# A perceiver layer on eight cores: gate and up in two passes, and the rounding of the weight pieces dealt out anew

### Which function is being tuned?

```python
x = x + autocorrelation_attention(layernorm(x), ctx[:, :64])   # Wk, Wq, Wv, Wo; 16 heads, 4 lags kept of 64
qkv = layernorm(x) @ W_qkv + b_qkv                             # x here 64 x 512
q = q / norm(q); k = k / norm(k)
x = x + (q * sum(k * v, over tokens)) @ W_out + b_out
# FFN, 512 -> 1408 -> 512; fp4(.) works on blocks of 16 along the last axis:
#   scale = max(max|block| / 6, 1e-12); block / scale is rounded to the grid 0, .5, 1, 1.5, 2, 3, 4, 6; times scale
t = fp4(layernorm(x))
h = silu(t @ fp4(w_gate).T) * (t @ fp4(w_up).T)
x = x + fp4(h) @ fp4(w_down).T
```

### What does the change do?

Rounding goes over to TensorE for twelve pieces (kinds P, Q, O): ScalarE writes minus the piece into PSUM (L) and the bend in bf16 (A), GpSimd (kind Q, eight pieces) or ScalarE (P, O) adds GRID (B), TensorE adds and subtracts the bend by products with plus and minus the identity (M), and the scaling W reads PSUM on VectorE (P, Q) or, after a copy by ScalarE (O), on GpSimd. Four pieces (K) keep S and T on GpSimd, one (D) on VectorE. Gate and up become two passes over 96 and 80 of each 176 columns, made of pieces 0 to 5 and of pieces 6 to 10. The second and third layernorm subtract only the mean; the scale goes into other operands (into the bias row of qkv, rk and the scale of the tokens' blocks). x, ctx and two tables come in one transfer, most zeros products are gone, eight banks of PSUM serve all, and all lists are in a new order.

```diff
-DOWN = [(0, 0), (0, 1), (0, 2), (0, 3), (1, 0), (1, 1), (1, 2), (1, 3), (0, 4), (1, 4), None]
-HCHUNKS = [(0, 3), (3, 1)]
+DOWN = [(0, 0), (0, 1), (0, 2), (1, 0), (1, 1), (1, 2), (0, 3), (0, 4), (1, 3), (1, 4), None]
+PARTS = [(0, 96), (96, 80)]
...
-POOL_ROUND = (2, 5, 8, 12)
+KINDS = "PQQQOQQQKPKQOKQDK"
+NON_D = [u for u in range(NU) if KINDS[u] != "D"]
+SLOTS = (5, 3, 1)
 LOADS = """
-    piece0 x early ctx rows piece1 wk late wq piece2 piece3 wv piece4 wo piece5 piece6 wkk piece7 wqq piece8 wvv
-    piece9 wout piece10 piece11 piece12 piece13 piece14 piece15 piece16
+    piece0 piece1 first rows piece2 late piece3 piece4 piece5 piece6 wk piece7 piece8 wq piece9 wv piece10 piece11
+    wo piece12 piece13 wkk wqq wvv piece14 wout piece15 piece16
 """
...
 PE_ORDER = """
-    fill108@0 ctx@0 pair0@1 y0@2 fill204@3 k@3 xdft@4 ks@0 fill302@1 q@1 fill403@3 corr@3 v@0 fill504@4 wT@4
-    ab@1 ot0@3 ot1 y1 fill601@0 pair1@0 fill705@4 xT@4 y2 kk@1 qq@3 vv@0 qT@4 norm@2 fill805@1 kvT@1 fill902@3
-    z@3 fill1004@0 pair2@0 fill1110@4 xq0@4 xq1@2 gu0@0 gu1@1 gu2@2 gu3@3 t0@4 fill1201@2 t1@2 fill1306@1 t2@1
-    hT0@0 t3@4 dn0@3 dn1 t4@2 t5@1 t6@0 t7@4 dn2 dn3 t8@2 t9@1 hT1@0 t10@4 dn4 dn5
+    prime ctx@1 pair0@0 M0 M1 fill104@1 biask@2 biasq@1 M2 k xdft@2 ks@0 M3 q M4 biasv@2 corr@1 M5 v wT@0 ab@1 M6
+    ot0@0 ot1 y0@2 y1 pair1@1 M7 xT@1 M9 y2 sdT@0 kk@1 qq@0 M11 norm@1 vv@2 qT@0 kvT@2 t0@0 z@1 M12 pair2@2 t1@0
+    fill212@2 t2@2 t3@1 xq0@0 xq1@2 M14 gu0 gu1 t4@0 t5@5 hT0@7 t6@6 t7@0 t8@7 dn0@5 dn1 dn2 hT1@4 t9@6 t10@0 dn3
+    dn4 dn5
 """
...
 ACT_ORDER = """
-    ctx A0 sd0 warmexp xn k A1 ks xdft lags A2 B2 v exp warmsqrt wT A3 ot sd1 A4 xT x0 A5 B5 kk sq0 A6 qq sq1 qT
-    root A7 A8 B8 sd2 warmsilu A9 x1 a0 A10 xq0 xq1 A11 A12 B12 A13 g0 g1 t0 t1 a1 A14 t2 hT0 t3 A15 t4 t5 t6
-    A16 t7 a2 t8 t9 hT1 t10
+    L0@1 A0 B0 A1 L1@0 sd0 ctx eye warmexp A2 L2@1 L3@0 A3 A4 xn k B4 xdft ks A5 L4@1 A6 L5@0 O4 lags exp L6@1 A7 wT
+    v warmsqrt A8 B8 ot A9 L7@0 B9 L9@1 xT sd1 x0 A10 sdT A11 B10 kk sq0 L11@0 qq sq1 root qT A12 L12@1 B12 t0 O12
+    sd2 t1 a0@1 x1 A13 t2 t3 A14 L14@0 xq0 B13 xq1 A15@0 warmsilu g0 A16 B16 a1@2 g1 t4 hT0 t5 t6 t7 a2@2 hT1 t8 t9
+    t10
 """
 DVE_ORDER = """
-    R0 statsa0 statsa1 C0 V0 lna0 lna1 lna2 R1 C1 V1 S0 lna3 lna4 lna5 lna6 T0 S1 R2 C2 V2 prod0 prod1 spec0
-    spec1 R3 C3 topk0 topk2 V3 topk1 R4 topk3 C4 V4 topk4 topk5 T1 o0 o1 R5 S3 T3 statsb0 C5 statsb1 V5 lnb0
-    lnb1 lnb2 R6 lnb3 lnb4 lnb5 lnb6 S4 T4 C6 V6 R7 R8 C7 V7 R9 kv S6 norm1 norm0 norm2 norm3 norm4 T6 norm5 C8
-    V8 aT S7 T7 z R10 statsc0 statsc1 C9 V9 lnc0 lnc1 R11 C10 lnc3 V10 R12 lnc2 lnc4 lnc5 lnc6 S9 T9 r0 C11 V11
-    c0 v0 n0 R13 s0 d0 m0 S10 T10 C12 V12 C13 V13 R14 R15 C14 V14 R16 S11 T11 S13 T13 C15 V15 u0 u1 r1 c1 v1 n1
-    r2 c2 v2 n2 s1 d1 m1 C16 V16 S14 T14 S15 T15 S16 T16 s2 d2 m2 out
+    R0 C0 V0 R1 C1 V1 statsa0 statsa1 R2 C2 V2 lna0 lna1 R3 C3 R4 C4 V3 lna2 lna3 V4 W0 W1 lna4 lna5 R5 R6 lna6 C5
+    V5 W2 R7 C6 V6 R8 W3 C7 V7 prod0 prod1 spec0 C8 spec1 R9 topk0 topk1 C9 V8 topk2 topk3 topk4 topk5 V9 W5 o0 o1
+    R10 C10 V10 W6 R11 statsb0 statsb1 lnb6 lnb0 lnb1 C11 lnb2 V11 lnb3 lnb4 lnb5 lnb7 R12 C12 W7 W9 R13 V12 norm1
+    norm C13 norm2 norm3 V13 norm4 W11 norm5 kv aT R14 R15 z C14 statsc0 C15 statsc1 R16 lnc6 lnc0 lnc1 r0 V14 c0 v0
+    n0 lnc3 lnc2 C16 lnc4 lnc5 lnc7 s0 d0 m0 V15 V16 W14 S15 T15 u0 r1 c1 v1 n1 s1 d1 m1 u1 r2 c2 v2 n2 s2 d2 m2 out
 """
 POOL_ORDER = """
-    N0 N1 W0 N2 N3 S2 W1 T2 N4 W2 N5 W3 N6 S5 N7 W4 T5 N8 W5 W6 N9 S8 W7 T8 N10 W8 W9 W10 N11 N12 N13 W11 S12
-    T12 N14 W12 N15 W13 W14 N16 W15 W16
+    N0 N1 B1 N2 N3 B2 N4 B3 N5 N6 B5 B6 N7 N8 N9 B7 N10 S8 T8 N11 W4 B11 S10 W8 N12 T10 W10 N13 W12 N14 N15 B14 S13
+    N16 T13 S16 W13 W15 T16 W16
 """
...
+        def shape(u):
+            return vb[:, NON_D.index(u) % NV, 0:piece_width(u)]
+        def written(u):
+            return ("dve_w", numbered("PQ", u)) if KINDS[u] in "PQ" else ("pool_w", numbered("DKOU", u))
+        def bend_ready(u):
+            return ("pool_grid", numbered("QU", u)) if KINDS[u] in "QU" else ("act_grid", numbered("PKO", u))
...
+                    pool.tensor_tensor(blocks(piece(i)), blocks(piece(i)), per_block(rcp[:, i, :], i),
                                        ALU.mult).then_inc(s["pool_norm"], 1)
+                elif st == "B":
+                    pool.wait_ge(s["act_bend_p"], numbered("PKQOU", i))
+                    pool.tensor_scalar(shape(i), shape(i), 1.0, GRID, ALU.mult, ALU.add).then_inc(s["pool_grid"], 1)
...
                 elif st == "W":
-                    if i in POOL_ROUND:
-                        pool.wait_ge(s["pool_round"], by_pool(i))
+                    if KINDS[i] == "K":
+                        pool.wait_ge(s["pool_round"], numbered("K", i))
+                    elif KINDS[i] in "OU":
+                        pool.wait_ge(s["act_out"], numbered("OU", i))
                     else:
-                        pool.wait_ge(s["dve_round"], by_vector(i))
...
+                        pool.wait_ge(s["dve_round"], numbered("D", i))
+                    pool.tensor_tensor(scaled(i), blocks(piece(i)), per_block(scl[:, i, :], i),
                                        ALU.mult).then_inc(s["pool_w"], 1)
...
-                    g, n = HCHUNKS[i]
-                    act.wait_ge(s["pe_gu"], 1)
-                    act.activation(silu[:, hcols(i)].rearrange("p (g n) -> p g n", g=n),
-                                   pool5[:, g:g + n, 0:GW], ACT.Silu).then_inc(s["act_silu"], 1)
+                    act.wait_ge(s["pe_gu"], i + 1)
+                    act.activation(silu[:, hcols(i)].rearrange("p (g n) -> p g n", g=G),
+                                   banks[:, G * i:G * i + G, 0:PARTS[i][1]], ACT.Silu).then_inc(s["act_silu"], 1)
...
+                    act.activation(shape(i), piece(i), ACT.Square, scale=BEND).then_inc(s["act_bend_p"], 1)
                 elif st == "B":
-                    act.wait_ge(ld["late"], 16)
-                    act.wait_ge(s["act_bend_p"], by_pool(i))
-                    act.activation(vb[:, 0:piece_width(i)], vb[:, 0:piece_width(i)], ACT.Identity, bias=grid)\
-                        .then_inc(s["act_grid_p"], 1)
+                    act.wait_ge(s["act_bend_p"], numbered("PKQOU", i))
+                    act.activation(shape(i), shape(i), ACT.Copy, bias=GRID).then_inc(s["act_grid"], 1)
+                elif st == "O":
+                    act.wait_ge(s["pe_round"], numbered("PQOU", i))
+                    act.activation(piece(i), laid(i), ACT.Copy).then_inc(s["act_out"], 1)
+                elif st == "L":
+                    act.wait_ge(s["pool_norm"], i + 1)
+                    before = slot_before[st, i]
+                    if before:
+                        name, value = slot_freed(before)
+                        act.wait_ge(s[name], value)
+                    else:
+                        act.wait_ge(s["pe_prime"], 1)
+                    act.activation(laid(i), piece(i), ACT.Copy, scale=-1.0).then_inc(s["act_lay"], 1)
                 elif st in ("A", "a"):
                     data = piece(i) if st == "A" else tokens_part(i)
...
-                    unshift(data, bend).then_inc(s["dve_round"], 1)
+                    unshift(data, bent("A", i, w)).then_inc(s["dve_round"], 1)
+                elif st == "W":
+                    dve.wait_ge(s["pe_round"], numbered("PQOU", i))
+                    dve.tensor_tensor(scaled(i), blocks(laid(i)), spread(sc, nb, QB),
+                                      ALU.mult).then_inc(s["dve_w"], 1)
...
-                        dve.tensor_scalar(xn[:, :], bank(("y", "z")[n - 1], 0)[:, 0:HALF], means, rs[:, 0:1],
-                                          ALU.subtract, ALU.mult).then_inc(s["dve_xn"], 1)
+                        dve.tensor_scalar(xn[:, :], bank(("y", "z")[n - 1], 0)[:, 0:HALF], means, None,
+                                          ALU.subtract).then_inc(s["dve_xn"], 1)
+                    elif n == 1:
+                        seen(step[st, 5])
+                        dve.wait_ge(ld["late"], 16)
+                        dve.tensor_scalar(sdind[:, :], late_sb[:, C_NIND:C_NIND + NH], rs[:, 0:1], negw[:, 0:1],
+                                          ALU.mult, ALU.mult).then_inc(s["dve_sdind"], 1)
+                    else:
+                        seen(max(step[st, 5], step["c", 0]))
+                        step[st, 7] = mark(dve.tensor_scalar(scl_n, small_x(224, 0)[:, 0:16], rs[:, 0:1], None, ALU.mult))
...
+                elif st == "M":
+                    pe.wait_ge(s["act_eye"], 2)
+                    pe.wait_ge(s["act_lay"], numbered("PQOU", i))
+                    name, value = bend_ready(i)
+                    pe.wait_ge(s[name], value)
+                    for by in (plus, minus):
+                        for j in range(halves(i)):
+                            ins = pe.matmul(laid(i)[:, j * 512:(j + 1) * 512], by[:, :], shape(i)[:, j * 512:(j + 1) * 512],
```

(96 more changed lines are left out.)

293 lines of the change are left out of this document (157 added, 136 removed).

### What did one profiled run look like?

The page is one execution under the profiler, slowest core; times in us unless marked ns, Lnnn a source line. Parts: engine busy times, 40 slices in busy tenths (PEclk is TensorE's granted clock), DMA queues, the critical chain, the costliest instruction groups (busy, mean ns, idle before and its releaser), DMA issues. The chain is left out here.

```text
span 119.5 us, 2045 instructions; the slowest of 8 cores (113.5 to 119.5 us)
## 1 busy us (share of the span) xinstructions
PE 87.3 (73%) x784; PEld 58.6 (49%) x784; DVE 82.2 (69%) x152; ACT 44.4 (37%) x73; POOL 80.7 (67%) x48
## 2 busy tenths in 40 slices
PE   6539999969278839999399620047899968399881
PEld 6437647545174525446275620046455537357550
DVE  0528544994996499921996999989985449967611
ACT  4004346055531048703036261134264044664560
POOL 1060650329479992999279599998999999547700
PEclk9999999985955898559968998555589888859999
DMA  3899999999999999995400200000000000000001
GB/s 125 195 297 301 321 332 351 332 322 347 333 365 317 355 343 328 319 318 144 156 0 9 79 3 0 0 5 0 5 0 5 3 0 0 0 5 0 0 0 44
DMA packets 4333, 18.10 MB, mean 151 GB/s; under 512 B 482, under 2 KB 866, under 8 KB 3298
## 3 DMA queue, kind: packets, MB, share of 16 engines
q1 hardware_dynamic: 4324, 17.98, 46.3%
HBM read 17.85 MB, written 0.13 MB: 150 GB/s over the span
## 5 line engine op out<-in xcount | busy, mean ns | idle before, releaser
L364 POOL TENSOR_TENSOR raw<-raw,rcp 128x1024 f32<-128x1024 f32 (+1 forms) x17 | 31.9, 1880 | 22.9 <-DVE rcp L535 22.9
L382 POOL TENSOR_TENSOR wgu<-raw,scl 128x1024 f32<-128x1024 f32 x11 | 21.7, 1987 | 5.1 <-DVE raw L513 5.1
L503 DVE TENSOR_REDUCE small<-raw 128x64 f32<-128x1024 f32 (+1 forms) x17 | 19.7, 1172 | 4.4 <-DMA raw<-in_w_gate_up 4.4
L509 DVE SCALAR_TENSOR_TENSOR raw<-va,raw 128x1024 f32<-128x1024 f32 (+1 forms) x13 | 15.2, 1172 | 7.6 <-ACT va L472 7.6
L781 PE MATMUL pool<-idle 128*128 128x128 f32 x110 | 19.0, 328 | 1.9 <-POOL lags L360 1.0
L781 PEld LDWEIGHTS pool<-idle 128*128 128x128 f32 x110 | 17.0, 234 | 4.5 <-issue 3.2
L472 ACT ACTIVATE va<-raw 128x1024 f32<-128x1024 f32 (+1 forms) x13 | 12.9, 993 | 10.2 <-DVE raw L513 4.4
L513 DVE SCALAR_TENSOR_TENSOR raw<-va,raw 128x1024 f32<-128x1024 f32 (+1 forms) x13 | 15.3, 1180 | 0.3
L382 POOL TENSOR_TENSOR raw<-raw,scl 128x1024 f32<-128x1024 f32 (+1 forms) x6 | 10.7, 1785 | 4.5 <-DVE raw L513 4.5
L894 PE MATMUL pool<-wgu,xqT 32*64 32x352 f32 x256 | 12.3, 549 | 1.2 <-POOL wgu L382 1.2
L878 PE MATMUL pool<-early_sb,xq 64*32 64x64 f32 x128 | 3.6, 309 | 9.6 <-DVE xq L576 9.6
(11 more groups left out here) (129 smaller groups left out, 111.7 us busy)
## 6 DMA issues: line engine op xcount, KB each, us to landing
raw<-in_w_gate_up SPq DMA_DIRECT2D x11, 512.0 KB, 21.4
raw<-in_w_down SPq DMA_DIRECT2D x5, 512.0 KB, 14.2
w_first<-in_Wk SPq DMA_DIRECT2D x1, 1024.0 KB, 9.6
w_first<-in_Wq SPq DMA_DIRECT2D x1, 1024.0 KB, 12.5
w_first<-in_Wv SPq DMA_DIRECT2D x1, 1024.0 KB, 16.4
wo<-in_Wo SPq DMA_DIRECT2D x1, 1024.0 KB, 20.9
wkk<-in_Wkk SPq DMA_DIRECT2D x1, 1024.0 KB, 24.5
wqq<-in_Wqq SPq DMA_DIRECT2D x1, 1024.0 KB, 25.4
```

The lines of the kernel that those rows point to most:

```text
L364: pool.tensor_tensor(blocks(piece(i)), blocks(piece(i)), per_block(rcp[:, i % NI, :], i), ALU.mult).then_inc(s["pool_norm"], 1)
L382: pool.tensor_tensor(dst, blocks(piece(i)), per_block(scl[:, i % NS, :], i), ALU.mult).then_inc(s["pool_w"], 1)
L503: return mark(dve.tensor_reduce(dst, blocks(data), AX_X, ALU.max, apply_absolute_value=True))
L509: return mark(dve.scalar_tensor_tensor(data, bend, GRID, data, ALU.add, ALU.add))
```

### What were the times without the change?

| | before |
|---|---|
| time, median of 3 (us) | 119.88 (118.93 to 120.05) |
| span of the profiled execution, slowest core (us) | 119.5 (cores 113.5 to 119.5) |
| PE busy (us) | 87.3 |
| VectorE busy (us) | 82.2 |
| GpSimd busy (us) | 80.7 |
| ScalarE busy (us) | 44.4 |
| DMA in 0 to 15, 15 to 30, 30 to 45 us (GB/s) | 247, 338, 344 |
| mean granted TensorE clock of the core | 0.822 |

### What did the forecast say?

It took the attentions' chain alternating with the weight-quantising pipe as the bound, the pipe setting the end (96 to 104 us); the other path, 119.9 less 9 less 4, gave 103 to 107. Forecast 104 us, range 96 to 112.

### Faster or slower?

The edit saved 6.6% of the run time.

| | before | after |
|---|---|---|
| time, median of 5 (us) | 120.05 (118.93 to 120.65) | 112.26 (111.22 to 114.44) |
| ratio after to before | | 0.934, 95% interval 0.922 to 0.945 |
| span of the profiled execution, slowest core (us) | 119.5 | 109.1 (cores 105.2 to 109.1) |
| VectorE, GpSimd, ScalarE, TensorE busy (us) | 82.2, 80.7, 44.4, 87.3 | 73.7, 68.7, 60.4, 81.9 |

The kernel became faster by 6.6%, half of what was forecast (104 us), and the time lies just outside the range of 96 to 112 us.

What follows compares the result with a forecast made beforehand.

Steps and rivals of the forecast that it cites:

- the tail: After gate and up, the second part of h needs about 12 us of short steps to the store, not 21.
- the foreign work and the norm steps around the tokens: Between xn and the first product on quantised tokens, 3 to 4 of 7.9 us go; norm steps ahead of xn go, unsized.
- the late start of the first attention: wk and wq are loaded behind more pieces, so the first attention starts some 5 us later.
- the sum: Whole path: 119.9 less 9 less 4, with a few us more from the first attention's denser order, gives 103 to 107.
- The "few us" for a denser order: In the first attention, a denser order brings a few us more gain, without an exact size.
- a danger: TensorE's and ScalarE's fixed orders let late pieces hold the chain; ten 1.5 us waits and additions over 2.15 us give 123.
- The ten scalings: VectorE gives up twelve pairs of additions (about 28 us) and gets ten scalings, 12 us: 16 us less, near 66.
- The pipe's sum: GpSimd, quantising weight pieces, has 68 to 76 us of work and some 28 us idle: an end at 96 to 104.
- the constant additions: GpSimd gets eight, bounded by its slowest pass, 2.15 us, and half of that: 9 to 17 us.
- the wait for reciprocals: GpSimd's 22.9 us wait for reciprocals that VectorE made late is cut by half.

### Why was the prediction right or wrong?

**The main cause of the gain.** The kernel went from 120.05 to 112.26 us, and the whole gain stands behind the gate and up products: from their end to the last addition the median core took 19.9 us before and 11.0 after, while their end hardly moved (93.5 and 93.9 us). What left this stretch is the rounding of w_down's pieces. Before, on the profiled core, VectorE still rounded three of them between 103.8 and 112.6 us; GpSimd's last scaling ended at 110.3 us in the median core, and at 96.5 after the change. For that the silu of the first pass has to come early: with it made to wait for the second pass, the stretch was 16.5 us, as TensorE waited 5.0 us for the scaling of a w_down piece that the silu had held back by way of ScalarE's list. The first part of h, held back as well, was ready 0.35 us behind that piece, so what the two passes are worth by themselves is not separated from it.

The rounding moved to TensorE is what lets gate and up end no later. With all of it put back on VectorE and GpSimd and the rest of the change kept, the stretch behind them stayed short (10.2 us), but they ended at 108.8 us, and the kernel took 125.5 us, 2.6% more than the kernel before. A lower TensorE clock and untuned lists have a share in that.

**Right in size, by another mechanism: the tail.** The prediction put the stretch behind gate and up at 12 us after 21, as short steps of the second part of h. On the profiled cores it was 11.8 after 20.5. But TensorE sets it and not those steps: it was busy 11.4 of the last 12.3 us with turning w_down and the down product, and h was ready 0.9 us before TensorE came to it. On the four cores with a granted clock of 1.00 there it took 10.1 to 10.2 us, on the four with 0.81 it took 11.8. So the size is in part luck.

**Right: the foreign work and the norm steps around the tokens.** It took 3 to 4 us of foreign work out between the third norm's xn and the product on tokens; 7.9 us became 5.2, a little less than that. The norm steps ahead of xn, which it named without a size, gave more: 5.3 us from the statistics to xn became 1.2. In the second layernorm the same trick gave nothing, 5.6 us from the statistics to kk's product before and 5.9 after. TensorE's list has the turned deviations ahead of that product, and it waited 1.56 us there for a VectorE instruction on two columns, which itself waited for GpSimd. With an operand of that instruction in PSUM the 5.9 us were 4.5.

**Wrong, and the step that failed: the late start of the first attention.** The prediction said that it would start some 5 us later, as the weights of k and q (wk, wq) are loaded behind more pieces, and then left this out of the sum (119.9 less 9 less 4). It started 8.4 us later by k's and by q's product, and 9.9 later where VectorE took q's product up. The "few us" for a denser order did come: from there to the third norm's statistics passed 36.6 us and not 40.6, so 5.9 us of delay were left. In the median core the sum reads so: up to those statistics 5.9 us more (a few us less forecast), from them to the tokens' product 6.7 less (4 forecast), from there to the end of gate and up 1.1 more (not in the sum), and behind that 8.9 less (9 forecast). That makes 8.6 us less. The late start is what parts 104 from 112: 112.3 less 9.9 would be 102.4 (an estimate).

**What made the start late.** The load and TensorE's list are late there together. With wk and wq loaded one piece earlier, k's product still began at 22.7 us, behind the rounding of piece 2 in TensorE's list; q's began 0.5 us earlier, and VectorE took it up at 32.0 us against 32.1. That kernel took 112.8 us; a gain of up to a microsecond is not ruled out. With all rounding taken off TensorE, it waited about 4 us for the load of wk instead and began k's product at 22.1 us. Both made earlier together was not tested.

**A small loss that it named only as a danger.** Gate and up started 2.3 to 3.2 us after the end of the tokens' product, against 1.2 before, since TensorE's list has the rounding of a w_down piece ahead of them. On the profiled core TensorE waited 1.4 us there for GpSimd's constant addition.

**What filled VectorE was mis-sized too.** VectorE was busy 41.9 of the 45 us from 15 to 60, against 31.6 before, just where the attentions need it. The ten scalings were put at 1.17 us each. The two of w_down took 1.23, but the eight of gate and up 1.90, because they wrote SBUF in steps of 704 elements; VectorE's busy time was 73.7 us, not 66. Eight times 0.7 us, 5.8 us, is most of the difference. With these written in the order of the destination, one took 1.19 us and the kernel 109.7 us. The Trainium skill, "SBUF — State Buffer", section "Door 1: The DMA port swizzle", says that accesses in SBUF which cross from one 16-byte line to the next pay a penalty; the 1.90 against 1.19 us agree for VectorE. GpSimd's scalings to the same place show next to no such penalty (1.99 us against 1.93 for w_down's, in the trace before).

**What the prediction did not see at all.** Four short VectorE instructions on the attentions' chain took 5.0 us together on the profiled core, as each ended 0.03 to 0.05 us after the GpSimd instruction beside it. With one operand of each moved to PSUM they took 0.9 us beside the same kind of GpSimd work, and the kernel 106.3 us, the largest gain of any edit here. The Trainium skill, "SBUF — State Buffer", section "Who interferes with whom", states the rule: a VectorE instruction with two SBUF inputs (against a GpSimd instruction that reads SBUF), or one in a 2-port mode, needs the port pair that GpSimd uses, and whoever comes second waits for the whole instruction. The traces agree with that: one of the four read two SBUF tensors, and with an operand in PSUM none waited. In what mode the other three ran, no trace shows. Before the change such waits were shorter: on the profiled core one instruction of the chain waited so, for 1.30 us in all, and on other cores up to three, of 0.59 to 1.19 us.

**The pipe's sum held in its work and failed in its idle time.** GpSimd's 68.7 us are at the low edge of the 68 to 76 forecast, with the constant additions at 1.05 us, the lower bound. But its idle time was taken to shrink to 28 us and stayed at 40.4 (109.1 less 68.7); the wait for reciprocals in it fell from 22.9 to 15.8 us and not to half. After the change GpSimd does not set the end: it was done 10 us before the last addition on the profiled core. Its idle time says what it waits for, not when the kernel ends.

### What carries over to other kernels?

When work moves to another engine, price it by where it reads and writes there, not by its element count, and count that engine's load in the stretch where the critical chain needs it, not over the whole span. When a term is named as a loss ("starts 5 us later"), put it in the sum. On a chain that VectorE shares with a busy GpSimd, look for short instructions that end just when GpSimd's does, and try them with one tensor input in PSUM; here four edits of this kind gained 6.0 us of 112.3.

### What did the runs show of the hardware that was not expected?

- VectorE reading PSUM in steps of 16 elements cost nothing to see (1.19 us for 128 x 1024), while writing SBUF in steps of 704 cost 0.7 us more (1.90).
- A VectorE instruction on 2 columns with its tensor operands in SBUF took 1.61 us beside a GpSimd multiplication, and 0.22 with one of them in PSUM (as an instruction of another kind). One on 16 x 64 stayed the same kind: 1.44 us with its input in SBUF, 0.27 in PSUM. Reciprocals of 128 x 64 from SBUF to SBUF took 0.53 to 0.55 us beside GpSimd or not.
- The granted TensorE clock differs by core within one execution of one program (0.847 to 0.937 in the mean after the change). Behind gate and up it was 1.00 on four cores and 0.81 on the other four, and the same work took 10.1 to 10.2 us there and 11.8 us here.
- The tokens were ready at 72.9 to 77.5 us over the cores of that execution, and not in the order of the clock: the latest core had the highest mean, 0.937. The slowest core sets the time, so medians over cores separate an edit from this better than one profile does.
